# Half-length odd-frequency tables in the Fourier stages, and three stages of the first layer reordered

### What does this kernel compute?

```python
# layer 0, for each direction
u = jax.nn.silu(causal_conv1d(xm, conv_w, conv_b))
x_dbl = jnp.einsum('bld,kd->blk', u, xproj_w)
dt, Bm, Cm = jnp.split(x_dbl, [DT_RANK, DT_RANK + D_STATE], axis=-1)
delta = jax.nn.softplus(jnp.einsum('blr,dr->bld', dt, dtproj_w) + dtproj_b)
...
y = selective_scan(u, delta, A, Bm, Cm, D)
return y * jax.nn.silu(z)
...
return jnp.einsum('ble,de->bld', y_f + y_b, p['out_proj_w'])
```

```python
# layers 2 and 3
h = jnp.einsum('bnc,hc->bnh', x, w1)
h = jax.nn.relu(_bn(h, bn1_gamma, bn1_beta, bn1_mean, bn1_var))
X = jnp.fft.fft(h, axis=1, norm='ortho')
...
xr = jax.nn.relu(X.real * rd - X.imag * idg + rb)
xi = jax.nn.relu(X.imag * rd + X.real * idg + ib)
y = jnp.fft.ifft(xr + 1j * xi, axis=1, norm='ortho').real.astype(jnp.float32)
o = jnp.einsum('bnh,ch->bnc', y, w2)
```

### What does the change do?

In `attention`, the odd frequencies are split into 8j+1 and 8j+5. Differences a quarter apart are combined with the factor sqrt(1/2) on VectorE (`pq`, `tz`), and each of the two groups goes through a table over 256 positions with 256 columns (real and imaginary); the inverse goes the same way back (`ov`, `vd`, and four scaled sums into `xo`). The turn is rearranged: at turn k the engines work on images k+2 (norm), k+1 (first matmul), k (transform), k-1 (pointwise part), k-2 (second matmul and inverse matmuls) and k-3 (last sums and store). The input is loaded a second time, into `xr`, for the residual.

In `l0_scan_inputs`, minus the absolute value is taken by setting the sign bit, the sum with the maximum is one VectorE instruction (`softplus`), which leaves GpSimd with nothing to do, and TensorE makes the deltas one tile ahead.

In `l0_out_proj`, input buffers are four deep, images pass one at a time with a lag of a turn between steps, and SyncE issues the stores. The same arithmetic is done as before.

```diff
-            @block.gpsimd
-            def _(pool):
-                def turn(k, s):
-                    for t in range(T):
-                        pool.wait_ge(lnd, nth(T * k + t))
-                        pool.tensor_tensor(dl[:, s % 2, t, :], dl[:, s % 2, t, :], ln[:, t, :], ALU.add).then_inc(sumd, 1)
-
-                turns(pool, turn, 0, 0, UNROLL, ITEMS)
...
-                        dve.tensor_scalar(dl[:, p, t, :], pd[:, (s + t) % 2, :], 0.0, None, ALU.max).then_inc(plus, 1)
-                        dve.wait_ge(plus, nth(T * k + t))
-                        dve.wait_ge(expd, nth(T * (k - 1) + t))
-                        dve.scalar_tensor_tensor(out=ab[:, t, :], in0=dl[:, p, t, :], scalar=-2.0, in1=pd[:, (s + t) % 2, :],
-                                                 op0=ALU.mult, op1=ALU.add).then_inc(absd, 1)
+                        if here(k):
+                            dve.wait_ge(dtm, nth(T * k + t))
+                            dve.wait_ge(expd, nth(T * (k - 1) + t))
+                            dve.tensor_scalar(ab[:, t, :].bitcast(I32), pd[:, (s + t) % 2, :].bitcast(I32), SIGN, None, ALU.bitwise_or).then_inc(absd, 1)
+
+                    def softplus(t):
+
+                        if here(k):
+                            if t == 0:
+                                dve.wait_ge(s_dl[p], (k - p) * 8)
+                            dve.wait_ge(lnd, nth(T * k + t))
+                            dve.scalar_tensor_tensor(out=dl[:, p, t, :], in0=pd[:, (s + t) % 2, :], scalar=0.0, in1=ln[:, t, :],
+                                                     op0=ALU.max, op1=ALU.add).then_inc(sumd, 1)
 
                     for t in range(T):
                         times_u(t)
+                        minus_abs(t)
                         convolve(t)
-                        minus_abs(t)
+                        softplus(t)
...
-                    def deltas(t):
+                    def deltas(k, s, t):
...
-                        pe.wait_ge(absd, nth(T * k + t - 2))
+                        pe.wait_ge(sumd, nth(T * k + t - 2))
...
                     for t in range(T):
+                        if t < T - 1:
+                            deltas(k, s, t + 1)
+                        else:
+                            deltas(k + 1, s + 1, 0)
                         turn_du(t)
-                        deltas(t)
...
-        yf, yb, z = (r.sb(n, [128, 2, 2, HW]) for n in ("yf", "yb", "z"))
-        xin, xo, xc, sq, xn = (r.sb(n, [C, 2, HW]) for n in ("xin", "xo", "xc", "sq", "xn"))
+        yf, yb, z = (r.sb(n, [128, SEQS, 2, HW]) for n in ("yf", "yb", "z"))
+        xin = r.sb("xin", [C, SEQS, HW])
+        xo, xc, sq, xn = (r.sb(n, [C, 2, HW]) for n in ("xo", "xc", "sq", "xn"))
...
+                def load(c, s):
+                    p, h = s // 2, s % 2
+                    for dst, ys, at in ((yf, ysf, c * 3), (yb, ysb, (FRAMES - 1 - c) * 3)):
+                        m = at + p * 24
+                        sp.dma_start(dst[:, s, 0, :], one(ys, m + h)).then_inc(s_in[s], 16)
+                        sp.dma_start(dst[0:DHIGH, s, 1, :], one(ys[:, 64 * h:64 * h + 64, :], m + 2)).then_inc(s_in[s], 16)
+                    image = FRAMES * s + c
...
+                def turn(c, s):
+                    k = c * SEQS + s
+                    c1, s1, k1 = ahead(c, s, 1)
+                    if there(k1):
+                        sp.wait_ge(resid, nth(k1))
                         sp.sem_inc(passed, 1)
-                        sp.wait_ge(resid, nth(k - 2))
+                        sp.dma_start(one(xm, FRAMES * s1 + c1), xo[:, s1 % 2, :]).then_inc(s_xm[s1 % 2], 16)
+                    if there(k):
+                        if there(k + SEQS):
+                            load(c + 1, s)
+                        sp.wait_ge(xnd, nth(k))
                         sp.sem_inc(passed, 1)
...
+                def turn(c, s):
+                    k = c * SEQS + s
+                    c1, s1, k1 = ahead(c, s, 1)
+                    c2, s2, k2 = ahead(c, s, 2)
+                    if there(k1):
+                        dve.wait_ge(proj, nth(k1))
+                        dve.wait_ge(s_xm[s1 % 2], (k1 - s1 % 2) * 8)
+                        dve.tensor_tensor(xo[:, s1 % 2, :], xin[:, s1, :], po[:, s1 % 2, :], ALU.add).then_inc(resid, 1)
+                    if there(k2):
+                        dve.wait_ge(s_in[s2], c2 * 112 + 112)
+                        for q, rows in parts:
+                            dve.tensor_tensor(yf[rows, s2, q, :], yf[rows, s2, q, :], yb[rows, s2, q, ::-1], ALU.add)\
+                               .then_inc(ysum, 1)
+                        for q, rows in parts:
+                            dve.wait_ge(ysum, nth(2 * k2 + q))
+                            dve.tensor_tensor(z[rows, s2, q, :], yf[rows, s2, q, :], z[rows, s2, q, :], ALU.mult)\
...
+                    if there(k):
+                        p = s % 2
+                        dve.wait_ge(rstd, nth(k))
...
+                def turn(c, s):
+                    k = c * SEQS + s
+                    c1, s1, k1 = ahead(c, s, 1)
+                    c2, s2, k2 = ahead(c, s, 2)
+                    if there(k):
+                        pe.wait_ge(sqr, nth(k))
+                        average(s % 2, sq).then_inc(var, 1)
+                    if there(k1):
+                        pe.wait_ge(resid, nth(k1))
+                        pe.wait_ge(lnv, nth(k1 - 2))
+                        average(s1 % 2, xo).then_inc(mean, 1)
+                    if there(k2):
...
+                def turn(k, s):
+                    if there(k + 4):
+                        sp.wait_ge(cent, nth(k))
+                        sp.sem_inc(passed, 1)
+                        load(k + 4, s)
+                    p = (s + 1) % 2
+                    if there(k - 3):
+                        sp.wait_ge(resid, nth(k - 3))
+                        sp.sem_inc(passed, 1)
+                        sp.dma_start(one(t_out, k - 3), xo[:, p, :]).then_inc(s_x[p], 16)
+                    if there(k - 1):
+                        sp.dma_start(xr[:, p, :], one(t_in, k - 1)).then_inc(s_xr[p], 16)
...
+                def transform(k, s, odd):
+                    p = s % 2
+                    for c in range(2):
+                        chunk = slice(c * H2, (c + 1) * H2)
+                        for e in range(2):
+                            if c == 0:
+                                pe.wait_ge(spin if odd else quad, nth(4 * k + 2 + e if odd else 2 * k + e))
+                            for t in range(2):
+                                source, table = (tz[:, p, e, t, chunk], fo[:, e, t, :]) if odd else (te[:, p, e, t, chunk], fe[:, e, t, :])
+                                mm = pe.matmul(px[:, c, 2 * odd + e].rearrange("p a f -> p (a f)"), source, table,
+                                               start=(t == 0), stop=(t == 1))
+                        mm.then_inc(dft, 1)
...
@@ -1978,10 +1974,44 @@
                                                start=True, stop=True)
                             mm.then_inc(hmm, 1)
                     if there(k + 2):
-                        means(k + 2, s + 2)
-
-                means(0, 0)
-                turns(pe, turn, 1, 1)
+                        v = (s + 2) % UNROLL
+                        pe.wait_ge(s_in[v], (k + 2 - v) * (16 // UNROLL) + 16)
...
+                            mm = pe.matmul(pm[:, hs], avg[:, :], xin[:, v, hs], start=True, stop=True)
+                        mm.then_inc(mean, 1)
+                    if there(k):
+                        pe.wait_ge(reads, nth(8 * (k - 1) + 7))
...
+                        pe.wait_ge(sqr, nth(k + 2))
+                        for hs in HALVES:
+                            mm = pe.matmul(pm[:, hs], avg[:, :], sq[:, s % 2, hs], start=True, stop=True)
+                        mm.then_inc(var, 1)
+                    if there(k):
+                        transform(k, s, 1)
+                    if there(k - 2):
+                        pe.wait_ge(gev, nth(2 * (k - 2) + 1))
+                        pe.wait_ge(bnd, nth(2 * (k - 3) + 1))
+                        pe.wait_ge(lnv, nth(last(k + 2)))
+                        for e, table in ((2, io[:, 0]), (3, io[:, 1]), (0, ie[:, 0]), (1, ie[:, 1])):
+                            for a in range(2):
+                                mm = pe.matmul(pm[:, e * QUARTER:(e + 1) * QUARTER], gt[:, a, e, :], table[:, a, :],
+                                               start=(a == 0), stop=(a == 1))
+                        mm.then_inc(inv, 1)
+
...
-                           .then_inc(xnd, 1)
-                    if there(k):
+                    if there(k + 2):
+                        dve.wait_ge(mean, nth(k + 3))
+                        dve.wait_ge(xnd, nth(k))
...
                             dve.tensor_tensor(te[:, p, e], ts[:, p, 0:2, :], ts[:, p, 2:4, :], op).then_inc(quad, 1)
```

(185 more changed lines are left out.)

187 lines of the change are left out of this document (37 added, 150 removed).

### What does the profiler show before the change?

One profiled execution on the slowest core, in us unless ns is written; L12 is line 12 of the kernel. 1 busy time (PEld: TensorE's weight loads), 2 busy tenths in 40 slices (PEclk: granted clock), 3 DMA queues, 4 the chain that ended last, 5 costly groups with the idle time before them and its releaser, 6 DMA issues. The chain is left out here.

```text
span 20481.2 us, 269190 instructions
## 1 busy us (share of the span) xinstructions
PE 18308.0 (89%) x75272; PEld 10298.6 (50%) x75272; DVE 17098.0 (83%) x12555; ACT 15840.3 (77%) x24692; POOL 13907.5 (68%) x6884
## 2 busy tenths in 40 slices
PE   8799997999958899889899999999999999789798
PEld 3355553555523344335566666666666665245353
DVE  4899998899967499469899999999999999755666
ACT  7599995999934555567799999999999999234545
POOL 0399992899916488155599999999999999000101
PEclk9799997999989999999999999999999999799999
DMA  5688875888873411657633333333333333910303
GB/s 176 204 241 241 237 230 190 244 241 241 243 209 87 174 72 69 210 205 266 232 128 117 126 117 127 117 127 116 127 117 127 116 127 106 217 42 27 91 28 85
DMA packets 842574, 3172.29 MB, mean 155 GB/s; under 512 B 101542, under 2 KB 124682, under 8 KB 816140
## 3 DMA queue, kind: packets, MB, share of 16 engines
q1 hardware_dynamic: 820236, 3080.90, 47.0%
q10 hardware_dynamic: 20992, 75.51, 1.0%
HBM read 2317.15 MB, written 838.88 MB: 154 GB/s over the span
## 5 line engine op out<-in xcount | busy, mean ns | idle before, releaser
L1575 DVE TENSOR_TENSOR_SCAN l1s_h<-l1s_da,l1s_pd 128x1024 f32<-128x1024 f32 x3072 | 6818.6, 2273 | 329.2 <-PE l1s_pd L1510 246.3
L1613 ACT ACTIVATE l1s_dm<-l1s_dut,l1s_bt 128x384 f32<-128x384 f32 x7680 | 4182.5, 602 | 16.7 <-PE l1s_pd L1510 16.5
L1596 ACT ACTIVATE l1s_da<-l1s_dl,l1s_a 128x1024 f32<-128x1024 f32 x3072 | 3493.3, 1137 | 75.1 <-DVE l1s_h L1575 51.0
L1510 PE MATMUL l1s_pd<-l1s_id,l1s_dm 128*128 128x128 f32 x23040 | 3059.0, 275 | 159.9 <-DVE l1s_h L1575 116.1
L1510 PEld LDWEIGHTS l1s_pd<-l1s_id,l1s_dm 128*128 128x128 f32 x23040 | 2632.3, 142 | 826.8 <-issue 533.1
L1479 POOL TENSOR_TENSOR l1s_sm<-l1s_h 128x1024 f32<-128x1024 f32 x1024 | 2434.2, 2377 | 170.4 <-DVE l1s_h L1575 170.2
L1484 POOL TENSOR_TENSOR l1s_pb<-l1s_h,l1s_cc 128x1024 f32<-128x1024 f32 x1024 | 2436.5, 2379 | 1.0 <-DVE l1s_h L1575 0.3
L1488 POOL TENSOR_TENSOR l1s_pa<-l1s_sm,l1s_cc 128x1024 f32<-128x1024 f32 x1024 | 2433.6, 2377 | 0.0
L886 POOL TENSOR_TENSOR dw_acc<-dw_acc,dw_prod 128x961 f32<-128x961 f32 (+3 forms) x704 | 1573.2, 2281 | 1005.7 <-ACT dw_prod L839 997.5
L1520 PE MATMUL l1s_py<-l1s_pb,l1s_id 128*128 128x512 f32 x4096 | 2014.3, 614 | 215.2 <-POOL l1s_pb L1484 214.8
L2145 POOL CAST ffn_h<-ffn_z 128x1024 fp8e5<-128x1024 f16 x128 | 181.0, 1415 | 2894.7 <-DVE ffn_z L2165 2889.6
(11 more groups left out here) (300 smaller groups left out, 32080.3 us busy)
## 6 DMA issues: line engine op xcount, KB each, us to landing
l1s_cc<-crows SPq DMA_DIRECT2D x1024, 512.0 KB, 3.7
l0sf_cc<-l0crowsf SPq DMA_DIRECT2D x512, 512.0 KB, 5.8
l0sb_cc<-l0crowsb SPq DMA_DIRECT2D x512, 512.0 KB, 5.4
l0sf_cc<-l0crowsf SPq DMA_DIRECT2D x512, 256.0 KB, 7.7
l0sb_cc<-l0crowsb SPq DMA_DIRECT2D x512, 256.0 KB, 7.1
dls<-l1p_dl SPq DMA_DIRECT2D x192, 512.0 KB, 7.0
duts<-l1p_dut SPq DMA_DIRECT2D x64, 1536.0 KB, 5.8
l1s_dut<-duts SPq DMA_DIRECT2D x64, 1536.0 KB, 7.2
```

The lines of the kernel that those rows point to most:

```text
L1510: mm = pe.transpose(pd[:, s % 2, blk * 128:blk * 128 + 128], dm[:, rnd % 2, blk, j * 128:j * 128 + 128], idt[:, :])
L1575: dve.tensor_tensor_scan(h[:, s % 4, :], da[:, j, :], pd[:, s % 2, :], 0.0, ALU.mult, ALU.add)\
L1596: act.activation(da[:, j, :], dl[:, half, j, :], ACT.Exp, scale=a[:, HT * half + j, n:n + 1])\
L1613: ins = act.activation(dm[:, rnd % 2, blk, :], dut[:, half, blk, :], ACT.Identity, scale=bt[:, half, blk, n:n + 1])
```

### How long did it take before?

| | us |
|---|---|
| time, median of 3 runs | 20492.61 (20491.51 to 20494.03) |
| the profiled execution | 20482.76, its span 20481.2 |
| TensorE matmul busy | 18308.0 (89%) |
| VectorE busy | 17098.0 (83%) |
| ScalarE busy | 15840.3 (77%) |
| GpSimd busy | 13907.5 (68%) |
| mean granted clock of TensorE | 0.957 |

### What did the forecast say?

Bounds taken: TensorE in attention, VectorE in scan inputs, data movement in output; gains of 265, 140 and 60 us sum to 465, giving 20030 us. Range: from 22 us an image and 25 us a turn to little gain outside attention.

### What happened to the run time?

Run time went down by 3.3%.

The changed kernel takes 19830.92 us (median of 4 runs, 19813.4 to 19836.15) against 20493.32 us: a ratio of 0.9673, 95% interval 0.9656 to 0.969, 662 us faster.

The account below looks back on a forecast made before the run.

Parts of the forecast that it names:

- TensorE bounds attention: Both attention stages: TensorE, busy 797 of 860 us against VectorE's 528, was taken to set the time.
- lags of a turn hide most waits: Attention: the reason given for expecting 23 us an image, against about 28 before.
- The saving in TensorE's work: Attention's half-length tables: 3.5 us an image saved in the odd transform, 2.0 in the inverse; TensorE from 26 to 20.7.
- the time of an image in attention: Both attention stages: 23 us instead of 28, so 320 us over 64 images, 265 after filling and draining.
- Filling and draining: Both attention stages: 55 us taken off the gain because filling and draining get longer.
- Scan inputs: Scan-input stages, VectorE-bound: a turn from 32.5 to 28 us, 5.6 from GpSimd's sum less waits; 140 us over 32 turns.
- Output stage: Output stage of layer 0: DMA share from 0.78 to near 0.92, about 2 of 16 us an image, 60 us.
- The strongest way to slower: Attention: new order closes a TensorE-ScalarE-VectorE wait loop, 34 us an image instead of 28, about 20680 us; no chance given.

Follow-up runs that it names:

- the four variants: Changed kernel with full-length tables (20139.4 us), attention's old order (20416.28 us), one GpSimd sum a tile put back (19921.19 us), or deltas not made ahead (20115.62 us).

### Why was the prediction wrong?

**Main cause.** Of the 662 us, about 426 came from the two attention stages, and they came from two edits that need each other: the new order opens a closed loop of waits that had set the time of an image, and the half-length tables lower TensorE's own work, which lay just under it. In the first attention stage (952.8 us before), the new order with the old full-length tables took 890.3 us, 62 less; the half-length tables in the old order took 1027.0 us, 74 more; both together took 736.5 us, 216 less. For the whole program that is 20139 us, 20416 us and 19831 us, against 20493 us before; all three keep the changes of the other stages, which gave 149 us in the scan-input stages and 71 to 94 us in the output stage.

**"TensorE bounds attention" was wrong as it was meant.** TensorE was busy 797 of 860 us, and the prediction took this for the bound. The timeline of the kernel before shows a loop of 27.6 us an image in which VectorE was idle for 10.05 us, waiting for the transform and ScalarE's reads, and TensorE's next transform waited for VectorE's differences. The half-length tables took 5.5 us of work from TensorE, yet with the old order kept, and so in this loop, an image took 30.7 us. TensorE's work was a second limit close behind: with the new order and the old tables it was busy 99% and an image took 25.9 us. That the forecast gain in attention had the right sign owes something to luck: less work on TensorE alone would not have given it. The change cut the loop as well, of which the prediction said only that lags of a turn hide most waits.

**The saving in TensorE's work was right.** The forecast was 5.5 us an image less, from about 26 to 20.7. In 500 us of the second attention stage the changed kernel has 490.98 us busy for 24.1 images, 20.4 us. VectorE came to 20.0 us, where 20.7 were forecast.

**The step that failed is the time of an image in attention, forecast at 23 us and measured at 20.8.** The prediction added 2.3 us of waits to 20.7 us of work. With the new order hardly any were left: 20.8 us an image against 20.4 us of work, TensorE 98% and VectorE 96% busy at the same time. The gain forecast was 5 us an image (28 to 23), the measured one about 7 (27.9 to 20.8), which over 64 images is some 130 us more. Filling and draining was the other part: 55 us were taken off for the two stages. The first stage before held 32 images of 27.9 us and about 60 us more, after the change 32 of 20.8 us and about 71 us more, so about 20 us for both stages if the second is like the first. Together that is about the 161 us by which attention was better, and these alone put the time below the range.

**Scan inputs: right in sum.** Forecast 28 us a turn of three tiles and 140 us for both stages, measured 27.2 us and 149 us. GpSimd's sums did hold up VectorE: the longest convolution step went from 3452 to 1286 ns when they were gone, and with sums put back that no engine waited for, the stages grew by 47 and 41 us. This is a little over half of the gain of 149 us. The prediction had put 5.6 us a turn on this mechanism, and the sums put back cost 2.8, so it was in part luck that other gains filled the sum. The Trainium skill, page "SBUF — State Buffer", section "SBUF: two separate sides", describes the mechanism: VectorE with two SBUF inputs and GpSimd reading SBUF exclude each other on a shared port pair for a whole instruction. The traces agree: the convolution step reads two SBUF tiles, and in the run with sums put back both sides were held up, the steps to 1.75 us in the mean, from 1.28, and the sums to 3.10 us, where a sum took 2.34 us in the kernel before. Where the other half comes from was not isolated. It needs the deltas made a tile ahead: with them made in their old place the two stages grew by 144 and 146 us, above their times before the change.

**Output stage: right in direction, too small.** Forecast 60 us, measured 94 in the trace of the changed kernel. One trace of this stage is not exact: in those of the four variants, which leave it as changed, it took 447.4 to 462.6 us where the changed kernel took 439.7, so its gain lies between 71 and 94 us. The change took this stage from a DMA share of 0.78 at 223 GB/s to 1.03 at 273 GB/s, so the ceiling taken for the forecast, a share of 0.92, was too low. That transfers now bound the stage is read from this share and was not tested. Whether the four-deep buffers, the lag or the stores issued by SyncE did it was not tried apart.

**The strongest way to slower did exist, but not in this change.** The prediction's rival was that the new order closes a loop of waits and an image takes 34 us. The new order opened the loop. A loop of waits through TensorE, ScalarE and VectorE that outweighs the shorter tables is what the half-length tables made in the old order: 30.7 us an image, TensorE's granted clock at 0.50 for part of each.

### What carries over to other kernels?

An engine at 93% busy need not be the only bound: look in the timeline for a point where another engine stands idle once a turn, follow its releaser round, and if the chain closes on itself within a turn, its length is the period. Take work off an engine and open the loop together, and time each alone too, as one alone can even cost time. When images pass with lags and two engines have nearly equal work, expect a time close to the larger sum of work and add little for waits (here 20.8 us for 20.4 us of work). Before forecasting a stage that moves much data, ask how far its DMA share can rise; here it rose from 0.78 to 1.03.

### What did the hardware show beyond expectation?

With the half-length tables in the old order, a wait of about 5.8 us in each image (5.87 in the turn looked at) went with a fall of TensorE's granted clock from 1.00 to 0.50. The sixteen 256-column records behind the wait took 6.31 us, the same number of the same shape right after them 3.62 us. The Trainium skill, page "TensorE: Matmul & The Clock Gate", section "What's actually happening", gives two levels, 1.2 and 2.4 GHz, the lower one when TensorE is idle; the 0.50 and 1.00 of this trace are these two. So a wait on TensorE cost 2.7 us more than its own length, and it did so on the very chain that set the period.

In both of these runs the later starter of VectorE and GpSimd was held up. The first pair of lines is from the kernel before, the second from the run with the GpSimd sums put back at another point of the tile:

```profile
598.65 2.34 POOL L391 TENSOR_TENSOR l0pf_dl<-l0pf_dl,l0pf_ln 128x1024 f32<-128x1024 f32 x1 [6.92 <-ACT l0pf_ln L548]
598.70 3.37 DVE L419 SCALAR_TENSOR_TENSOR l0pf_u<-l0pf_xb,l0pf_cw,l0pf_u 128x1024 f32<-128x1024 f32 x1
```

```profile
607.62 5.76 DVE L427 SCALAR_TENSOR_TENSOR l0pf_u<-l0pf_xb,l0pf_cw,l0pf_u 128x1024 f32<-128x1024 f32 x3
...
607.85 3.24 POOL L399 TENSOR_TENSOR l0pf_spare<-l0pf_spare 128x1024 f32<-128x1024 f32 x1 [5.84 <-DVE l0pf_ab L443]
```

In the kernel before, the convolution step at 598.70 us began 0.05 us after a sum and took 3.37 us instead of 1.28. With the sums put back, the one at 607.85 us began 0.23 us after the first of three steps and took 3.24 us; the mean of these sums was 3.10 us, against 2.34 before. It was not the convolution steps alone that were held up: the fp32 TENSOR_SCALAR that starts each of their chains, with one SBUF tile as input, took 0.80 us and at most 0.82 in the changed kernel, and up to 2.85 us with the sums put back.
